# A new order of the engines' queues in the modulation stage of a three-block decoder

## The diff under test

The lists of work of all five queues are replaced by one periodic order for each engine, with a batch's work spread over three turns of the loop (four on VectorE's count). `exists(b)` leaves out batches that are not there, at both ends. The transposed probabilities `pT` and the reciprocals `rden` get two buffers, alternating by unit; the input rows `x` get one instead of two. Batch 0's fills use one PSUM bank like all others. ScalarE takes batch b's fills 2 to 5 only after the scores of batch b-2, and VectorE's wait for the transposes is moved from before the reciprocal to behind it. Shown is the core of the diff.

```diff
-        x = [m.sb(f"x{i}", [P, J, D]) for i in range(2)]
+        x = m.sb("x", [P, J, D])
...
-        mx, den, rden = m.sb("mx", [P, 4, J]), m.sb("den", [P, 4, J]), m.sb("rden", [P, 4, J])
+        mx = m.sb("mx", [P, 4, J])
+        den, rden = m.sb("den", [P, 4, J]), [m.sb(f"rden{i}", [P, 4, J]) for i in range(2)]
         e_f, p_n = m.sb("e_f", [P, 4, 3, P]), m.sb("p_n", [P, 4, 3, P])
-        pT = [m.sb(f"pT{i}", [P, 4, 3, P], F32R) for i in range(2)]
+        pT = [[m.sb(f"pT{b}{i}", [P, 4, 3, P], F32R) for i in range(2)] for b in range(2)]
         th, modh = m.sb("th", [RANK, SEQ]), m.sb("modh", [RANK, SEQ])
...
-        SLOTS = ((0, 1), (2, 3), (4, 5), (6, None))
-        def bank(b, s):
-
-            return m_ps if b == 0 and s % 2 else f_ps
...
             def load(b):
-                if b >= 2:
-                    sp.wait_ge(normed, b - 1)
-                sp.dma_start(x[b % 2][:, :, :], x_v[b]).then_inc(x_in[b % 2], 16)
+                if not exists(b):
+                    return
+                wait(sp, normed, b)
+                sp.dma_start(x[:, :, :], x_v[b]).then_inc(x_in, 16)
 
...
-            load(1)
-            store_inputs(0)
-            for b in range(NB):
-                if b + 2 < NB:
-                    load(b + 2)
-                if b + 1 < NB:
-                    store_inputs(b + 1)
-                sp.wait_ge(modh_ready, b + 1)
-                sp.dma_start(modh_d[:, b * SEQ:(b + 1) * SEQ], modh[:, :]).then_inc(modh_out, 16)
-                if b == 1:
+            for n in range(NB + 2):
+                load(n + 1)
+                store_inputs(n)
+                store_modulation(n - 2)
+                if n == 2:
                     prefetch_weights()
-                if b == 3:
+                if n == 4:
                     prefetch_inputs()
...
-            power(0)
-            power(1)
-            normalise(0)
-            for u in range(UNITS):
-                b, g = u // 4, u % 4
-                if u + 1 < UNITS:
-                    normalise(u + 1)
-                if g == 2 and b + 2 < NB:
-                    power(b + 2)
+            for n in range(NB + 2):
+                normalise(n - 2, 0)
+                power(n)
+                normalise(n - 2, 1)
+                normalise(n - 2, 2)
+                normalise(n - 2, 3)
 
...
             def fill(b, s):
-                dst = bank(b, s)
-                if b or s >= 2:
-                    pe.wait_ge(fill_split, FILLS * b + s if b else max(s - 1, 2))
+                if not exists(b):
+                    return
+                dst = f_ps
+                wait(pe, fill_split, FILLS * b + s)
...
-            for s in range(FILLS):
-                fill(0, s)
-            score(0)
-            score(1)
-            for u in range(UNITS):
-                b, g = u // 4, u % 4
-                slots = SLOTS[g] if b + 1 < NB else (None, None)
-                transpose_p(u, 0)
-                if u + 2 < UNITS:
-                    score(u + 2)
-                transpose_p(u, 1)
-                if slots[0] is not None:
-                    fill(b + 1, slots[0])
-                if g == 0:
-                    h_a(b)
-                weigh(u)
-                if slots[1] is not None:
-                    fill(b + 1, slots[1])
+            for n in range(NB + 2):
+                fill(n - 1, 5)
+                transpose_p(n - 2, 2, 1)
+                score(n - 1, 1)
+                weigh(n - 2, 1)
+                transpose_p(n - 2, 3, 0)
+                fill(n - 1, 6)
+                score(n - 1, 2)
+                transpose_p(n - 2, 3, 1)
+                fill(n, 0)
+                weigh(n - 2, 2)
+                transpose_p(n - 1, 0, 0)
+                fill(n, 1)
+                weigh(n - 2, 3)
+                fill(n, 2)
+                score(n - 1, 3)
+                transpose_p(n - 1, 0, 1)
+                fill(n, 3)
+                transpose_p(n - 1, 1, 0)
+                h_a(n - 1)
+                fill(n, 4)
+                transpose_p(n - 1, 1, 1)
+                score(n, 0)
+                weigh(n - 1, 0)
+                transpose_p(n - 1, 2, 0)
 
         @block.scalar
...
-            for s in range(FILLS):
-                keep_high(0, s)
-            copy_scores(0)
-            exponentials(0, 0)
-            exponentials(0, 1)
-            copy_scores(1)
-            for u in range(UNITS):
-                b, g = u // 4, u % 4
-                slots = SLOTS[g] if b + 1 < NB else (None, None)
-                if g == 0 and b:
-                    tanh(b - 1)
-                copy_p(u, 0)
-                if u + 1 < UNITS:
-                    exponentials(u + 1, 0)
-                if u + 2 < UNITS:
-                    copy_scores(u + 2)
-                copy_p(u, 1)
-                if u + 1 < UNITS:
-                    exponentials(u + 1, 1)
-                for s in slots:
-                    if s is not None:
-                        keep_high(b + 1, s)
-            tanh(NB - 1)
+            for n in range(NB + 2):
+                exponentials(n - 1, 0, 1)
+                keep_high(n - 1, 6)
+                copy_p(n - 2, 3, 1)
+                copy_scores(n - 1, 2)
+                keep_high(n, 0)
+                keep_high(n, 1)
+                exponentials(n - 1, 1, 0)
+                copy_p(n - 1, 0, 0)
+                exponentials(n - 1, 1, 1)
+                keep_high(n, 2)
+                copy_scores(n - 1, 3)
+                tanh(n - 2)
+                copy_p(n - 1, 0, 1)
+                exponentials(n - 1, 2, 0)
+                keep_high(n, 3)
+                copy_p(n - 1, 1, 0)
+                exponentials(n - 1, 2, 1)
+                keep_high(n, 4)
+                copy_p(n - 1, 1, 1)
+                exponentials(n - 1, 3, 0)
+                copy_scores(n, 0)
+                copy_p(n - 1, 2, 0)
+                exponentials(n - 1, 3, 1)
+                copy_p(n - 1, 2, 1)
+                keep_high(n, 5)
+                copy_scores(n, 1)
+                exponentials(n, 0, 0)
+                copy_p(n - 1, 3, 0)
 
         @block.vector
...
-            def normalise(u):
-
+            def normalise(b, g):
+                if not exists(b):
+                    return
+                u = 4 * b + g
                 dve.wait_ge(exped, 2 * u + 2)
-                if u:
-                    dve.wait_ge(p23_ready, u)
-                    dve.wait_ge(pT_done, 2 * u - 1)
-                nc.vector.reciprocal(rden[:, :, :], den[:, :, :]).then_inc(rden_ready, 1)
+                wait(dve, p23_ready, u - 1)
+                nc.vector.reciprocal(rden[u % 2][:, :, :], den[:, :, :]).then_inc(rden_ready, 1)
                 dve.wait_ge(rden_ready, u + 1)
+                wait(dve, pT_done, 2 * u - 1)
                 for h in (0, 1):
-                    nc.vector.tensor_scalar(p_n[:, h, 0, :], e_f[:, h, 0, :], rden[:, h, 0:1], None, ALU.mult)
-                    last = nc.vector.tensor_scalar(p_n[:, h, 1:3, :], e_f[:, h, 1:3, :], rden[:, h, 1:2], None, ALU.mult)
+                    nc.vector.tensor_scalar(p_n[:, h, 0, :], e_f[:, h, 0, :], rden[u % 2][:, h, 0:1], None, ALU.mult)
+                    last = nc.vector.tensor_scalar(p_n[:, h, 1:3, :], e_f[:, h, 1:3, :], rden[u % 2][:, h, 1:2], None,
+                                                   ALU.mult)
                 last.then_inc(p01_ready, 1)
 
-            def split_p(u, i):
...
-            squares(0)
-            normalise_inputs(0)
-            squares(1)
-            for s in range(FILLS):
-                keep_low(0, s)
-                if s == 1:
-                    normalise_inputs(1)
             dve.wait_ge(mask_ready, 3)
-            add_mask(0)
-            maxima(0)
-            normalise(0)
-            add_mask(1)
-            maxima(1)
-            for u in range(UNITS):
-                b, g = u // 4, u % 4
-                slots = SLOTS[g] if b + 1 < NB else (None, None)
-                if g == 0 and b:
-                    modulate(b - 1)
-                split_p(u, 0)
-                if u + 2 < UNITS:
-                    add_mask(u + 2)
-                split_p(u, 1)
-                if u + 2 < UNITS:
-                    maxima(u + 2)
-                if slots[0] is not None:
-                    keep_low(b + 1, slots[0])
-                if u + 1 < UNITS:
-                    normalise(u + 1)
-                if slots[1] is not None:
-                    keep_low(b + 1, slots[1])
-                if b + 2 < NB:
-                    if g == 2:
-                        squares(b + 2)
-                    if g == 3:
-                        normalise_inputs(b + 2)
-            modulate(NB - 1)
-
+            for n in range(NB + 4):
+                split_p(n - 3, 0, 1)
+                modulate(n - 4)
+                add_mask(n - 3, 3)
+                keep_low(n - 2, 3)
+                split_p(n - 3, 1, 0)
+                maxima(n - 3, 3)
```

(142 more changed lines are left out.)

34 lines of the change are left out of this document (24 added, 10 removed).

## The program it belongs to

```python
def _L0_ffn_ref(hidden_states, ln1_w, ln2_w, Wq, Wk, Wv, Wo, A, B, W_in_base, W_up_base, W_down):
    residual = hidden_states
    x = _rmsnorm(hidden_states, ln1_w)
    attn = _attention(x, Wq, Wk, Wv, Wo)          # causal, 16 heads of 32
    mod = MOD_SCALE * jnp.tanh(attn @ A)
    h = _rmsnorm(residual, ln2_w)
    gate_pre = h @ W_in_base.T + mod * (h @ A) @ B
    gate = jax.nn.silu(gate_pre)
    up = h @ W_up_base.T
    mlp_out = gate * up @ W_down.T
    return residual + mlp_out
```

## Where the time went without the edit

| | |
|---|---|
| time, median of 3 | 2998.39 us (2994.71 to 2999.29) |
| profiled execution, its own time | 2997.77 us |
| its span in the trace | 2996.0 us |
| TensorE, VectorE, ScalarE, GpSimd busy, whole kernel | 84%, 64%, 52%, 35% |
| mean granted TensorE clock | 0.915 |
| modulation stage, from its first fill to its last product with h @ A | 2039.9 to 2424 us |
| from one batch's product to the next | about 43.6 us |

### Its profile

The page is one execution under the profiler, slowest core; times in us unless marked ns, Lnnn a source line. Parts: engine busy times, 40 slices in busy tenths (PEclk is TensorE's granted clock), DMA queues, the critical chain, the costliest instruction groups (busy, mean ns, idle before and its releaser), DMA issues. The chain is left out here.

```text
span 2996.0 us, 45750 instructions
## 1 busy us (share of the span) xinstructions
PE 2528.6 (84%) x15656; PEld 2124.6 (71%) x15672; DVE 1920.5 (64%) x3277; ACT 1558.5 (52%) x3866; POOL 1043.8 (35%) x1085
## 2 busy tenths in 40 slices
PE   4777751089999999999999879966888879999998
PEld 3455531079999998888888768855777758888886
DVE  4777758767878877776766679755767741212232
ACT  1777757557777776676766644213555521212111
POOL 1222212156666666555655400421233311111111
PEclk7788775589999999999999989987999979999999
DMA  2001125664434443343333044431122031213212
GB/s 91 26 32 42 32 79 197 222 213 124 145 115 138 127 129 123 115 123 110 101 99 99 17 146 133 114 120 50 54 60 72 16 132 57 99 56 112 72 57 85
DMA packets 205305, 294.36 MB, mean 98 GB/s; under 512 B 45264, under 2 KB 136016, under 8 KB 196816
## 3 DMA queue, kind: packets, MB, share of 16 engines
q1 hardware_dynamic: 205104, 291.77, 30.2%
HBM read 228.68 MB, written 63.05 MB: 97 GB/s over the span
## 5 line engine op out<-in xcount | busy, mean ns | idle before, releaser
L1214 PE MATMUL at_pq_ps<-pw_w_hi,at_xq 128*128 128x512 f32 x512 | 215.3, 420 | 62.3 <-DMA at_xq<-xs 54.4
L2465 POOL TENSOR_TENSOR s_a_r<-s_a_f,s_a_r 128x512 fp32r<-128x512 f32 x64 | 82.5, 1290 | 459.0 <-ACT s_a_r L2544 459.0
L1383 ACT ACTIVATE at_e<-at_s_ps,at_nmax 128x256 f32<-128x256 f32 x512 | 236.6, 488 | 1.2 <-DVE at_nmax L1550 1.2
L2627 DVE TENSOR_TENSOR s_a_f<-s_g_s,s_u_ps 128x512 f32<-128x512 f32 x64 | 44.0, 688 | 286.2 <-PE s_u_ps L2496 264.0
L1393 ACT CAST at_pT_hi<-at_pT_ps 128x1024 fp32r<-128x1024 f32 x128 | 130.0, 1015 | 183.6 <-PE at_pT_ps L1297 183.6
L1443 POOL TENSOR_TENSOR at_q_rs<-at_q_var,at_half 128x4 f32<-128x4 f32 x128 | 128.6, 1004 | 250.7 <-DVE at_q_var L1506 250.7
L1550 DVE TENSOR_REDUCE at_nmax<-at_s_ps 128x4 f32<-128x1024 f32 x128 | 156.8, 1225 | 88.6 <-PE at_s_ps L1280 83.1
L1214 PE MATMUL at_pq_ps<-pw_w_lo,at_xq 128*128 128x512 f32 x512 | 205.2, 401 | 0.0
L1450 POOL TENSOR_TENSOR at_k_rs<-at_k_var,at_half 128x2 f32<-128x2 f32 x128 | 145.7, 1138 | 158.3 <-DVE at_k_var L1513 158.3
L2485 PE MATMUL s_g_ps<-ff_xT,s_w 128*128 128x512 f32 x768 | 192.0, 399 | 9.5 <-DVE s_w L2555 9.5
L2496 PE MATMUL s_u_ps<-ff_xT,s_w 128*128 128x512 f32 x768 | 189.1, 395 | 0.0
(11 more groups left out here) (298 smaller groups left out, 7840.7 us busy)
## 6 DMA issues: line engine op xcount, KB each, us to landing
at_xkv<-xs SPq DMA_DIRECT2D x64, 1024.0 KB, 5.0
at_xq<-xs SPq DMA_DIRECT2D x64, 512.0 KB, 3.8
ff_xT<-xnT SPq DMA_DIRECT2D x32, 1024.0 KB, 7.3
xs<-qi_xo SPq DMA_DIRECT2D x32, 512.0 KB, 4.3
cat<-at_cat SPq DMA_DIRECT2D x128, 128.0 KB, 1.8
s_yb<-cat SPq DMA_DIRECT2D x64, 256.0 KB, 2.9
s_raw<-in_wproj SPq DMA_DIRECT2D x32, 256.0 KB, 3.3
xnT<-s_xT SPq DMA_DIRECT2D x16, 512.0 KB, 3.9
```

The costliest lines, as they stand in the source:

```text
L1214: last = nc.tensor.matmul(pq_ps[j][:, :], xq[d % NX][:, k, tok], w[:, par, k, 0:QC], start=(k == 0 and y == 0), stop=(k == KB - 1 and y == 1))
L1383: last = nc.scalar.activation(e[u][:, i, :], s_ps[:, i, :], ACT.Exp, bias=nmax[u][:, i:i + 1], accum_out=den[u][:, i:i + 1])
```

## A guess before measuring

The prediction took the modulation stage to be bound near TensorE; 5.0 us of waits removed less 0.5 us given back, 4.5 us a batch over seven batches, made 31 us and 2967 us expected, between 2951 and 2985 us.

## Timing with the edit

The edit saved 2.8% of the run time.

| | before | after |
|---|---|---|
| time, median | 2996.62 us | 2913.78 us (2911.27 to 2915.3, 4 executions) |
| span of the profiled execution | 2996.0 us | 2913.0 us |
| ratio | | 0.972 (95% interval 0.9706 to 0.9735) |

What follows compares the result with a forecast made beforehand.

Steps and rivals of the forecast that it cites:

- The direction: Modulation stage: the new queue order fills TensorE's idle time and makes the kernel faster, chance 0.87.
- the place: TensorE's idle time in the modulation stage, 7.9 us a batch, sitting before the transposes of the probabilities.
- 4.5 us a batch net: Modulation stage: 5.0 us of TensorE's waits removed less 0.5 us given back; 31 us over seven overlapped batches.
- the idle time ahead of the transposes of the probabilities: TensorE's waits for VectorE's split and normalised half, 5.6 us a batch, of which 5.0 us would go.
- stricter queues: Modulation stage: new waits caused by the fixed orders of the engines, 0.5 us a batch given back.
- a batch of 43 us: Modulation stage: time of a batch before the change, TensorE busy 35.1 us of it and idle 7.9 us.
- the floor of 35.5 us: Modulation stage: least time a batch, about 35.5 us, as the change moves no work between engines.
- The mechanism: Between halves of the transposes: at least a fill's 3.1 us, or a weighing with scores or transposes, covers TensorE's waits.
- only one unit's scores, or nothing: Old TensorE queue: all that stands between two halves, while a half needs 0.80 us of ScalarE and 0.95 us of VectorE.
- The second buffers let ScalarE run ahead: Modulation stage: second buffers of pT and rden let ScalarE and VectorE run ahead of the weighing; no separate size.
- At the ends nothing on balance: First and last batches: no net gain; batch 0 loses a PSUM bank but scores start earlier, the last stretch waits either way.

## Review

### Why the prediction was wrong

**The main cause of the 83 us.** Seven batches pass in 239.2 us instead of 320.1 us, because with the new queue orders TensorE never waits in the middle of the stage: 34.33 us a batch, back to back, where the old orders took 44.26 us on average, 36.7 us of them busy. TensorE's instructions are as long as before. The gain belongs to the orders, with the second buffer of the transposed probabilities (pT) that they need. With the buffers alone the kernel took 2996.61 us, no gain. The engines' orders must fit each other: in the new kernel with nothing changed but the place of ScalarE's copies of the scores (behind the copy of the first half two units earlier, while VectorE takes the two in the other order) the time was 3015.22 us, 101 us more and worse than before the change. Which of the new orders bring how much was not separated.

**The direction was right, and so was the place.** The forecast said that TensorE idles in the modulation stage and that a new order fills the gaps. VectorE and ScalarE have the same work as before, 31.6 and 26.6 us a batch after and 31.7 and 26.4 us before.

**The step that failed is the gain a batch, "4.5 us a batch net".** The forecast counted the idle time ahead of the transposes of the probabilities, 5.6 us a batch, took 5.0 us of it as curable, gave back 0.5 us for stricter queues, and multiplied by seven batches. The gain measured 9.9 us a batch between the stores of consecutive results, or 11.6 us from batch 0's last fill to batch 7's. Three things are in the difference. First, the batch had 7.9 us of idle time; all of it went and nothing was given back. Second, a batch of 43 us was taken for the step, where this one takes 43.89 us and six steps average 44.26 us. Third, the floor of 35.5 us came from TensorE's busy time and was too high, the true pace being 34.33 us. In this batch's step TensorE counts as busy 35.99 us at a granted clock of 1.00. Within a burst a matmul adds only the 0.12 us until the next one starts, but the last one before a wait its full 0.28 us (a fill of 24 takes 3.09 us, one matmul of it 284 ns on average); nine bursts of this batch end in a wait, which makes 1.4 of the 1.7 us by an estimate from these numbers. In 2120 to 2320 us of the kernel before matmuls are busy 166.1 us, 36.8 us a batch, while weight loads are busy 148.1 us, 32.8 us a batch; after, they are at 31.8 us a batch and 93% busy. The Trainium skill, "Perfetto Trace Analysis", section "Identifying the Most-Contended Engine", says that TensorE's matmul busy share is a poor measure of headroom and that the busy share of weight loads should be read. The trace agrees, if narrowly: a batch became shorter by 22%, where the matmuls, 83% busy before, leave 17% and the weight loads, 74% busy, leave 26%.

**The mechanism was half of the truth.** The forecast treated the waits between two halves as a lack of work on TensorE: put a fill there and they go. Done alone, with the old order otherwise, they did go (26.5 to 3.0 us in six batches) and the kernel took 2996.96 us, as long as before: all other waits of TensorE grew from 16.0 to 39.7 us, so that their sum stayed (42.5 and 42.7 us). A likely reason is a chain through ScalarE and VectorE: transposes, copy, exponentials, copy of later scores, mask, split, maxima, normalised half, next transposes. In one unit of the old order it takes 10.07 us with hardly a gap, and TensorE is busy only 7.4 us of them; in 11 of 24 units TensorE waits at the chain's end. Taking the scores out of that chain, on top of the moved fills, gave 3006.65 us: the wait for the normalised half went, but mask and maxima now delayed the fills' low parts, and the units without a full fill still had nothing to put in their gaps. The forecast had also read "only one unit's scores, or nothing" between two halves; in the old order scores stand there in all units but the last two, and the wait behind them varied from 0.27 to 2.16 us in the batch read, so lack of work alone did not set it. So the chain is seen in the trace, but no run shows what it cost, nor that opening it and spreading the fills evenly together suffice. The 3015.22 us show something else, what it costs when two engines take the same pieces in different orders. The Trainium skill, "PSUM — Partial Sum Buffer", section "Engine vs sequencer instructions", states that the queues of ScalarE, VectorE and GpSimd are strictly first in, first out. The traces agree: with the copies of the scores put back VectorE stood 6.13 us before a mask while the low part behind it was what TensorE waited for.

**"The second buffers let ScalarE run ahead" was too vague.** Alone they are worth nothing (2996.61 us), since the old order weighs a unit before the next one's transposes. In the new order the weighings themselves are the work between two halves, which one buffer of pT forbids: three of them moved ahead of the second half's transposes cost 36 us (2950.28 us), and one pT buffer on top of that 35 us more (2985.08 us), as ScalarE's copy then stands waiting for the weighing. What the second buffer of the reciprocals (rden) and the single buffer of the input rows do in the new order was not tried.

**"At the ends nothing on balance" is off by 2 us only, by luck of two large terms.** The start loses 9.5 us: six waits, 6.6 us together, for the one PSUM bank of batch 0's fills, where two banks alternated before and one such wait of 1.40 us stood, two units' scores taken in between, and 1.7 us until the first fill begins. The end wins 11.6 us. The weighings of the last units of batch 6 and the first units of batch 7 are then still there as work when the fills run out; but the granted clock was higher too, 0.94 against 0.80 before, worth at most some 6 us by an estimate from these shares, and the two were not separated.

**The clock.** Before the change the granted clock fell to 1.2 GHz six times, each time within about 1.2 us of the end of one of TensorE's waits, for 34 us in all between batch 0's last fill and batch 7's; after it stays at 2.4 GHz there. That is at most 17 us of the 81 us gained in that stretch, if TensorE had never waited. More than half of it lies before the first result is stored: in the six steps of 44.26 us the mean granted clock was 0.97, so at most 8 of the 60 us won there are the clock's. With matmuls of zeros put in some of the gaps the time at half clock fell to 24 us and the kernel took 2997.84 us, as long as before. Its exact share in the 83 us was not isolated.

### What to carry to other kernels

Where several in-order queues feed each other, a wait on the bottleneck engine is not a sum to be subtracted: follow the chain from one piece to the same piece of the next unit through every engine and compare it with the bottleneck's own work in that unit, unit by unit. Here moving some pieces only moved the waits (42.5 and 42.7 us); with all orders changed together the step became the bottleneck's pure work, 34.33 us, and the whole idle time was won. Keep the orders of two engines that take the same pieces the same. Give each dependent hand-over a piece of independent work that covers its round trip, and buy the buffer that lets such a piece stand there. Here one half's transposes start 2.83 us behind those of the half before where nothing stands between them (2326.60 and 2329.43 us, kernel after).

### What the runs showed of the hardware

The granted clock and the length of the matmuls tell the same. In the kernel after the record of the clock changes from half to full at about 2051.5 us; the fill that starts at 2046.60 us takes 5.26 us, the next one of the same form, at 2053.26 us, takes 3.12 us, each behind a wait of 1.40 us. The two fills in the timeline of TensorE, and the two stretches with the columns as above (granted clock 0.50 and 1.00):

```profile
2046.60 5.26 PE L2101 MATMUL s_f_ps<-s_xT,s_qk_w 128*128 128x256 f32 x24 [1.40 <-DVE s_xT L2309]
2053.26 3.12 PE L2101 MATMUL s_f_ps<-s_xT,s_qk_w 128*128 128x256 f32 x24 [1.40 <-DVE s_qkT L2309]
```
```profile
2041.60:2051.00 9.40, 6.60 (x28) 5.79 (x29) 2.69 (x6) 1.17 (x2) 0.90 (x2) 0.50 0.50 167
2052.00:2062.00 10.00, 7.12 (x72) 6.57 (x72) 2.62 (x5) 1.82 (x4) 0.00 (x0) 1.00 0.18 54
```

TensorE's busy time in a trace is not its least time: the same work counts as 35.99 us in a batch with waits and takes 34.33 us back to back, both at full granted clock.
